# Combination weights by DMA and POOL instead of by TensorE and VectorE, in an attention and mixture-of-experts kernel

## The chip, the cores and the metric

The kernel runs on 1 core of one Trainium2 chip, as one launch. The metric is the device time in microseconds (us), the median of the runs.

## The reference

Eight batches of 512 rows of 128 numbers pass through one layer: a layer norm with modulation, attention with 16 heads of 8 dimensions and a relative position table (plus a linear-attention branch), a residual, a second layer norm, and a mixture of 32 experts with a shared one. The part that the change touches is the combination of experts:

```python
combine = (jax.nn.one_hot(tki, E, dtype=tkw.dtype) * tkw[..., None]).sum(1)   # 8 of 32 experts, per row
g = jax.nn.silu(jnp.einsum('th,eih->tei', h, w_gate))                          # 64 inner units per expert
u = jnp.einsum('th,eih->tei', h, w_up)
routed = jnp.einsum('tei,ehi->th', g * u * combine[:, :, None], w_down)
shared = sg * (h @ sh_up.T) @ sh_down.T
return (routed + shared).reshape(B, S, Hd)
```

## The kernel before, in words

Each engine has its own program, written out by hand; semaphores order them, and each engine works strictly in its own order. The batch loop has two stages.

*Attention* (about 67 us a batch): TensorE makes 64 score tiles and the value products, ACT the exponentials. Beside it the next batch is normalised and projected, and its queries and keys are cut into bf16 pieces.

*After attention* (`after_attend`, about 88 us): 19 slots, `k` = 0 to 18. Three kinds of work are woven into one slot:

- The next batch's lead scores, whose maxima its exponentials need. For group `k` (0 to 15), POOL makes three operands (`group_operands`: L427 the content operand, L431 two table operands) and may do so as soon as group `k-2` is scored. TensorE multiplies four tiles (`lead_scores`, L1014 and L1018). The first tile waits for all operands of the group. ACT copies the tiles out (L501). VectorE takes maxima over keys in the next slot (`group_halves`, L745 and L749), TensorE turns them one slot later as its last product of the slot (`turn_maxima`, L966), and VectorE reduces them (`group_reduce`, L755).
- The expert blocks of the batch before (`feed`), two experts to a block, 16 blocks and the shared one, block `n = k-1`. TensorE makes the gate and up products in three parts each (L1100 to L1102), ACT the silu (L527), VectorE gate times up (`gate_block`, L768). TensorE then spreads the block's two rows of combination weights over 128 partitions by a product with a 0/1 matrix (`spread_block`, L1121), VectorE multiplies it in (`weigh_block`, L776), and TensorE adds the down product of the block before into one PSUM bank (`down_block`, L1131).
- The tail of this batch's attention: heads combined, residual, second norm (POOL does one power of -1/2, `second_norm`, behind the operands of group 4), the router, and three chains of small VectorE instructions (`rank_groups`, `choose_experts`, `weigh_experts`) in slots 5, 6 and 7. They stand between the gate multiply and the weighing of their slot.

VectorE's order within a slot is: half maxima, reduce, gate multiply, a chain if there is one, weighing. TensorE's order is: two lead tiles, gate, a lead tile, up, a lead tile, spread, down, turn.

Six batches (1 to 6) have lead scores and expert blocks in this stage. Batch 0 has no expert blocks and batch 7 no lead scores. Behind batch 7 its own expert blocks follow alone (`feed_last`, the tail).

SP issues all DMAs from one queue, in an order written out by hand. In `one_batch` it loads the next rows, stores the pieces to DRAM, loads this batch's rows again for the residual, loads the pieces back into stacks (`load_stacks`, 30 DMAs, L338 to L345), and at the end of the stage takes the maxima through DRAM (`load_maxima`, L356 to L361), for which the next attention waits. `store_out` follows.

The weights of the experts lie on partitions as three bf16 pieces (L876 to L879), turned by TensorE behind the last slot and copied by ACT (L571).

Of the kernel before, what the change touches and what calls it, by code (L numbers as in the profile page):

```python
# [34 lines left out]
F32 = mybir.dt.float32  # L35
# [6 lines left out]
P = 128  # L42
# [24 lines left out]
NGATED = 2  # L67
# [3 lines left out]
PREP_LINKS, OUT_LINKS = 18, 26  # L71
# [7 lines left out]
def build(nc, a, out):  # L79
    ctx = ExitStack()  # L80
    with ctx:
# [3 lines left out]
        def sem(name):  # L85
# [25 lines left out]
        sel32 = sb("sel32", [3 * E, E])  # L111
        sel = sb("sel", [3 * E, E, I], BF16)
# [42 lines left out]
        gated = spare[:, 6 * S:8 * S].rearrange("p (a q) -> p a q", a=NGATED)  # L155
        silu_g = spare[:, 8 * S:10 * S].rearrange("p (a q) -> p a q", a=2)
        inner = spare[:, 10 * S:12 * S].rearrange("p (a q) -> p a q", a=2)
        y_t = spare[:, 12 * S:13 * S]
# [6 lines left out]
        combine_t = sb("combine_t", [3 * E, S], BF16)  # L165
# [16 lines left out]
        combine_rest = sb("combine_rest", [P, KB, E])  # L182
        combine_pc = sb("combine_pc", [P, KB, 3, E], BF16)
# [18 lines left out]
        max_dram = nc.dram_tensor("max_rows_by_slot", [2, HP, NG, QG], BF16, kind="Internal").ap()  # L202
        lead_dram = nc.dram_tensor("q_lead_rows", [H, D, 2 * NG], BF16, kind="Internal").ap()
# [36 lines left out]
            sem(n) for n in ("logits_done", "sigmoid_done", "combine_done", "combine_turned", "combine_t_done"))  # L240

        gate_mm, up_mm, spread_mm, silu_done, gated_done, inner_done, down_mm = (
            sem(n) for n in ("gate_mm", "up_mm", "spread_mm", "silu_done", "gated_done", "inner_done", "down_mm"))
# [7 lines left out]
                   max_stored]  # L251
# [12 lines left out]
            (b_router[:], a["b_router"].partition_broadcast(P)), (sel32[:], a["sel"]),  # L264
# [31 lines left out]
        def _(sp):  # L296
# [34 lines left out]
            def load_stacks(b):  # L331
                sp.wait_ge(pieces_stored, ONE + 16 * N_STORES * (b + 1))
                sp.nop(nofuse=True)
                sp.wait_ge(scores_b, ONE + KB * NG * b)
                for s in range(2):
                    for r, (pq, _) in enumerate(PIECES):
                        rows = slice(SLOT * s + HD * r, SLOT * s + HD * (r + 1))
                        sp.dma_start(qst[rows, :, s, :], q_dram[0, pq].rearrange("(d a s) q -> s d a q", d=HD, s=2)[s]  # L338
                                     ).then_inc(stacks_in, 16)
                    for r, n, pq, pk in RUNS:  # L340
                        rows = slice(SLOT * s + HD * r, SLOT * s + HD * (r + n))
                        for dst, keys in ((kst, k_dram[0]), (kst_far, k_dram[1])):
                            sp.dma_start(dst[rows], keys[pk:pk + n].rearrange("r (d a s) q -> s (r d) a q", d=HD, s=2)[s]
                                         ).then_inc(stacks_in, 16)
                        sp.dma_start(qrel[rows].rearrange("p h q -> p (h q)"),  # L345
                                     q_dram[1 + s, pq].rearrange("(d h) q -> d (h q)", d=HD).unsqueeze(0).broadcast_to(
                                         [n, HD, H * S])).then_inc(stacks_in, 16)
# [32 lines left out]
            def one_batch(b):  # L380
# [5 lines left out]
                load_stacks(b + 1)  # L386
                load_maxima(b + 1)

            one_batch(0)
            with sp.Fori(1, B - 1) as t:  # L390
                one_batch(t)
                store_out(t - 1)
            load_for_output(B - 1)
            store_out(B - 2)
            store_out(B - 1)
# [4 lines left out]
        def _(pool):  # L400
# [34 lines left out]

            def second_norm(b):
# [28 lines left out]
        def _(act):  # L465
# [37 lines left out]
            def attend(b, prepare_next):  # L503
                for n in range(KB * NG):
                    kb, g, u = n // NG, n % NG, n // UNIT
                    if n % UNIT == 0:

                        act.wait_ge(pv_done, ONE + NU * b + max(u - 1, 0))
                    act.wait_ge(scores_b, ONE + KB * NG * b + n + 1)
# [24 lines left out]
            def after_attend(b, feed, maxima_next):  # L534
# [36 lines left out]
                act.copy(combine_t[:], bank[TAIL_BANK].bitcast(BF16)[0:3 * E, 0:S]).then_inc(combine_t_done, 1)  # L571
# [17 lines left out]
            act.wait_ge(tables_in, 16 * len(table_loads))  # L589
            act.copy(sel[:], sel32[:].unsqueeze(2).broadcast_to([3 * E, E, I])).then_inc(consts_ready, 1)  # L590
# [11 lines left out]
        def _(dve):  # L602
# [161 lines left out]
            def gate_block(f, n):  # L764
                e = (BLK + 1) * f + n
                dve.wait_ge(silu_done, e + 1)
                dve.wait_ge(up_mm, e + 1)
                dve.tensor_tensor(gated[:, n % NGATED, :], bank[5], silu_g[:, n % 2, :],  # L768
                                  ALU.mult).then_inc(gated_done, 1)

            def weigh_block(f, n):
                if n >= 2:
                    dve.wait_ge(down_mm, (BLK + 1) * f + n - 1)
                dve.wait_ge(gated_done, (BLK + 1) * f + n + 1)
                dve.wait_ge(spread_mm, BLK * f + n + 1)
                dve.tensor_tensor(inner[:, n % 2, :], bank[6], gated[:, n % NGATED, :],  # L776
                                  ALU.mult).then_inc(inner_done, 1)
# [22 lines left out]
            def after_attend(b, feed, maxima_next):  # L800
# [67 lines left out]
                def weigh_experts():  # L868
# [37 lines left out]
                for k in range(SLOTS):  # L906
# [12 lines left out]
                    if feed and 0 <= n < BLK:  # L919
                        weigh_block(b - 1, n)  # L920
# [6 lines left out]
            def feed_last(f):  # L927
                for n in range(BLK + 1):
                    gate_block(f, n)
                    if n < BLK:  # L930
                        weigh_block(f, n)
# [26 lines left out]
        def _(pe):  # L958
# [157 lines left out]
            def spread_block(f, n):  # L1116
                if n == 0:
                    pe.wait_ge(combine_t_done, f + 1)
                else:
                    pe.wait_ge(inner_done, BLK * f + n)  # L1120
                pe.matmul(bank[6], sel[:, 2 * n:2 * n + 2, :].rearrange("p e i -> p (e i)"), combine_t[:],  # L1121
                          start=True, stop=True).then_inc(spread_mm, 1)

            def down_block(f, n):
                if n < BLK:
                    pe.wait_ge(inner_done, BLK * f + n + 1)
                    src = inner[:, n % 2, :]
# [9 lines left out]
            def after_attend(b, feed, maxima_next):  # L1137
# [27 lines left out]
                for k in range(SLOTS):  # L1165
# [25 lines left out]
                turn(lambda n: bank[TAIL_BANK].bitcast(BF16)[0:3 * E, P * n:P * (n + 1)],  # L1191
# [110 lines left out]
```

## Time and profile before

| | |
|---|---|
| median of 3 runs | 1383.57 us (1383.1 to 1384.85) |
| profiled execution | 1377.94 us, its span 1376.1 us |
| TensorE products / weight loads busy | 1138.9 us (83%) / 739.7 us (54%) |
| VectorE / ACT busy | 724.4 us (53%) / 756.0 us (55%) |
| POOL busy | 372.0 us (27%) |
| mean granted clock of TensorE | 0.967 |

The profile is that of one execution, and its times are counted from the first instruction. Engines in it: PE is TensorE's products, PEld its weight loads, DVE VectorE, ACT ScalarE, POOL GpSimd, SP the engine that issues DMAs (SPq its queue). `L1121` is line 1121 of the kernel. Products are pipelined: one is shown longer than the time to the next, so the distance of two starts is what counts. Many of the tiles of this stage share the memory of the attention's `probs` and are named so; PSUM banks are all named `ps`.

### The profile page before, as it was taken

The page shows a single profiled execution, that of the slowest core. Times are in us where ns is not written, and L with a number is a line of the kernel's source. Part 1 is how long each engine was busy: PE and PEld are TensorE (multiplying, and loading weights), DVE is VectorE, ACT ScalarE, POOL GpSimd, SP SyncE. Part 2 cuts the span into 40 slices and gives each one's busy share as a digit, 9 for nine tenths or more (in the row PEclk, how much of TensorE's full clock was granted, in tenths as well). Part 3 has the DMA queues.
Part 4 walks back from the last instruction along what each step waited for, and adds up shares of the span by engine and source line. Part 5 has one row for each costly group of instructions (what it writes and reads, how often), then busy time and mean ns, then how long its engine had stood idle before and what let it go on. Part 6 is the DMA issues. An engine that isn't in the chain of part 4 may idle for free. (4 is left out here: it accounts for less than half of the span.)

```text
span 1376.1 us, 37217 instructions
## 1 busy us (share of the span) xinstructions
PE 1138.9 (83%) x14673; PEld 739.7 (54%) x14724; DVE 724.4 (53%) x1575; ACT 756.0 (55%) x1301; POOL 372.0 (27%) x428
## 2 busy tenths in 40 slices
PE   2556966898779989798798988799897987988898
PEld 1325733675457645575456754576455754566455
DVE  7784278226852377335862268523773358601654
ACT  1574665666447655465546664476554655465322
POOL 5681155014412144012420144111440124200000
PEclk9997998899999999999999999999999999999999
DMA  4520241025002230023200250022300242000000
GB/s 162 121 60 10 68 90 33 12 67 102 22 19 68 42 79 4 20 68 69 55 1 21 67 96 27 19 68 38 76 12 20 68 71 54 1 11 11 0 8 8
DMA packets 73627, 63.62 MB, mean 46 GB/s; under 512 B 23793, under 2 KB 71921, under 8 KB 72305
## 3 DMA queue, kind: packets, MB, share of 16 engines
q1 hardware_dynamic: 73456, 61.17, 18.8%
q8 instruction: 129, 2.11, 0.7%
q14 instruction: 42, 0.34, 0.1%
HBM read 42.14 MB, written 19.01 MB: 44 GB/s over the span
## 5 line engine op out<-in xcount | busy, mean ns | idle before, releaser
L501 ACT CAST copied<-ps 128x512 bf16<-128x512 f32 x512 | 283.7, 589 | 208.5 <-PE ps L1018 103.5
L511 ACT ACTIVATE probs<-ps 128x512 f32<-128x512 f32 x512 | 294.1, 598 | 171.4 <-PE ps L1052 142.4
L427 POOL TENSOR_TENSOR content_op<-q_pc,ownb 128x512 bf16<-128x512 bf16 x128 | 140.6, 1098 | 484.2 <-PE ps L1014 262.9
L1052 PE MATMUL ps<-qrel,rel 128*128 128x32 bf16 x5120 | 210.7, 194 | 0.0
L1052 PEld LDWEIGHTS ps<-qrel,rel 128*128 128x128 bf16 x5120 | 182.4, 103 | 0.0
L1045 PE MATMUL ps<-qst,kst 128*128 128x64 bf16 x2560 | 138.2, 200 | 49.5 <-DMA qst<-max_rows_by_slot 30.6
L431 POOL TENSOR_TENSOR rel_op<-lead,ownb 128x256 bf16<-128x256 bf16 x256 | 178.1, 716 | 0.0
L1045 PEld LDWEIGHTS ps<-qst,kst 128*128 128x128 bf16 x2560 | 104.4, 102 | 110.1 <-issue 70.4
L1068 PE MATMUL ps<-probs,v_ones 128*32 128x256 f32 x2048 | 158.6, 390 | 2.7 <-ACT probs L511 1.7
L755 DVE TENSOR_REDUCE col_max<-ps 128x4 bf16<-128x512 bf16 x128 | 89.2, 697 | 101.7 <-PE ps L966 101.7
L1131 PE MATMUL ps<-probs,wd 128*128 128x512 f32 x272 | 140.8, 598 | 1.7 <-DVE probs L768 1.7
L1014 PE MATMUL ps<-content_op,k_pc 128*128 128x512 bf16 x304 | 120.5, 396 | 24.7 <-ACT copied L501 20.4
L527 ACT ACTIVATE probs<-ps 128x512 f32<-128x512 f32 x136 | 81.8, 601 | 97.4 <-PE ps L1102 94.2
L1018 PE MATMUL ps<-rel_op,rel_lead 128*128 128x256 bf16 x640 | 125.4, 279 | 3.8 <-ACT copied L501 2.0
L768 DVE TENSOR_TENSOR probs<-ps,probs 128x512 f32<-128x512 f32 x136 | 93.0, 684 | 44.1 <-PE ps L1102 30.5
L745 DVE TENSOR_TENSOR copied<-copied 128x1024 bf16<-128x1024 bf16 x128 | 102.6, 801 | 4.5 <-ACT copied L501 4.5
L776 DVE TENSOR_TENSOR probs<-ps,probs 128x512 f32<-128x512 f32 x128 | 88.5, 692 | 17.4 <-DVE probs L768 12.7
L1121 PE MATMUL ps<-combine_t,sel 96*128 96x512 bf16 x128 | 49.6, 387 | 55.3 <-DVE probs L776 54.8
L905 DVE COPY probs<-ps 128x512 f32<-128x512 f32 x16 | 10.3, 686 | 149.1 <-PE ps L1068 149.1
L1018 PEld LDWEIGHTS ps<-rel_op,rel_lead 128*128 128x128 bf16 x640 | 64.4, 101 | 43.8 <-issue 4.1
L1014 PEld LDWEIGHTS ps<-content_op,k_pc 128*128 128x128 bf16 x320 | 31.2, 98 | 88.2 <-ACT copied L501 48.1
L1100 PE MATMUL ps<-h_hi,wg_lo 128*128 128x512 f32 x136 | 76.9, 565 | 0.9 <-issue 0.9
(172 smaller groups left out, 1577.6 us busy)
## 6 DMA issues: line engine op xcount, KB each, us to landing
qst<-q_pieces SPq DMA_DIRECT2D x96, 64.0 KB
qrel<-q_pieces SPq DMA_DIRECT2D x16, 384.0 KB
qrel<-q_pieces SPq DMA_DIRECT2D x16, 256.0 KB
q_pieces<-q_pc SPq DMA_DIRECT2D x8, 384.0 KB, 4.4
k_pieces<-k_pc SPq DMA_DIRECT2D x8, 384.0 KB, 4.9
q_pieces<-q_even SPq DMA_DIRECT2D x8, 384.0 KB, 3.6
q_pieces<-q_odd SPq DMA_DIRECT2D x8, 384.0 KB, 4.4
k_pieces<-far_pc SPq DMA_DIRECT2D x8, 384.0 KB, 5.5
```

What stands on the lines that cost most here:

```text
L427: pool.tensor_tensor(content_op[:, g % 2, :].rearrange("p (h q) -> p h q", q=QG), q_pc[:, 0, QG * g:QG * (g + 1)].unsqueeze(1).broadcast_t ...
L431: last = pool.tensor_tensor(rel_op[:, g % 2, 256 * u:256 * (u + 1)].rearrange("p (h i) -> p h i", i=H), lead[:, :, 2 * g + u:2 * g + u + 1 ...
L501: act.copy(copied[:, g % NCOPY, kb, :], bank[(KB * g + kb) % NLEAD]).then_inc(scores_copied, 1)
L511: act.activation(probs[:, u % 2, :, q0:q0 + QG], bank[n % NT].rearrange("p (h q) -> p h q", q=QG), ACT.Exp, scale=SCORE_SCALE).then_inc(ex ...
L745: dve.tensor_tensor(half[:, 0:2, :], half[:, 0:2, :], half[:, 2:4, :], ALU.max).then_inc(half_maxima, 1)
L768: dve.tensor_tensor(gated[:, n % NGATED, :], bank[5], silu_g[:, n % 2, :], ALU.mult).then_inc(gated_done, 1)
L1014: last = pe.matmul(dst, cut(keys[:, 0, :], kb), content_op[:, g % 2, :], start=True, stop=not near(kb, g), skip_group_check=True)
L1018: last = pe.matmul(dst.rearrange("p (h q) -> p h q", q=QG)[:, :, H * u:H * (u + 1)], rel_lead[:, t0:t0 + P], rel_op[:, g % 2, 256 * u:256 ...
L1045: last = pe.matmul(dst[:, 2 * QG * hp:2 * QG * (hp + 1)], cut(keys[:, hp, :], kb), qst[:, hp, :, QG * g:QG * (g + 1)], start=(hp == 0), st ...
L1052: last = pe.matmul(by_query[:, :, j:j + 2], rel[:, t0:t0 + P], qrel[:, :, q0:q0 + 2], start=False, stop=(j == QG - 2), skip_group_check=True)
L1068: last = pe.matmul(ps[32 * j:32 * (j + 1), 4 + c, QU * half:QU * (half + 1)], v_ones[:, kb, 4 * c + j, :], probs[:, u % 2, 4 * c + j, :], ...
L1131: pe.matmul(bank[7], wd[:, n, :], src, start=(n == 0), stop=(n == BLK)).then_inc(down_mm, 1)
```

## The change

The weights stay f32 and are no longer cut into pieces. TensorE turns them, ACT copies them to 32 partitions, and SP stores these to a DRAM buffer of 32 rows. For each block SP loads two of these rows back, each over 64 partitions, into one of three buffers. POOL multiplies gated and spread rows. The spread products, their 0/1 matrix and its set-up are gone. The down product of a block comes two blocks behind. `gated` and `inner` have three buffers instead of two. The loads for the blocks stand among the stack loads of the next batch: three ahead of them, then one behind every two, each (from the fourth on) waiting for the weighing three blocks before. ACT waits in the next attention, ahead of its ninth tile, until the store of the weights is through.

```diff
-NGATED = 2
+NGATED = 3
+NINNER = 3
+NSPREAD = 3
...
+            def store_combine(b):
+                sp.wait_ge(combine_t_done, b + 1)
+                sp.nop(nofuse=True)
+                sp.dma_start(combine_dram, combine_t).then_inc(combine_stored, 16)
+
+            def load_spread(f, n):
+
+                if n == 0:
+                    sp.wait_ge(combine_stored, ONE + 16 * (f + 1))
+                    sp.nop(nofuse=True)
+                    sp.wait_ge(inner_done, ONE + BLK * f)
+                elif n >= NSPREAD:
+                    sp.wait_ge(inner_done, ONE + BLK * f + n - NSPREAD + 1)
+                sp.dma_start(spread[:, n % NSPREAD, :].unsqueeze(1),
+                             combine_dram[2 * n:2 * n + 2].unsqueeze(1).broadcast_to([2, I, S])
+                             ).then_inc(spread_in[n % NSPREAD], 16)
+
+            def load_stacks(b, f=None):
...
+                if f is not None:
+                    for n in range(NSPREAD):
+                        load_spread(f, n)
...
+                def issue(dst, src):
+                    nonlocal issued
+                    sp.dma_start(dst, src).then_inc(stacks_in, 16)
+                    issued += 1
+                    n = NSPREAD - 1 + issued // 2
+                    if f is not None and issued % 2 == 0 and n < BLK:
+                        load_spread(f, n)
...
                 load_maxima(b + 1)
+                store_combine(b)
...
+            def weigh_block(f, n):
+                uses = len(range(n % NSPREAD, BLK, NSPREAD))
+                pool.wait_ge(spread_in[n % NSPREAD], 16 * (uses * f + n // NSPREAD + 1))
+                pool.nop(nofuse=True)
+                if n >= NINNER:
+                    pool.wait_ge(down_mm, (BLK + 1) * f + n - NINNER + 1)
+                    pool.nop(nofuse=True)
+                pool.wait_ge(gated_done, (BLK + 1) * f + n + 1)
+                pool.tensor_tensor(inner[:, n % NINNER, :], gated[:, n % NGATED, :], spread[:, n % NSPREAD, :],
+                                   ALU.mult).then_inc(inner_done, 1)
...
-            with pool.Fori(0, B - 1) as t:
-                first_norm(t + 1)
-                query_copies(t + 1)
-                for g in range(NG):
-                    group_operands(t + 1, g)
-                    if g == SECOND_NORM:
-                        second_norm(t)
-            second_norm(B - 1)
+            def one_batch(b, feed):
+                first_norm(b + 1)
+                query_copies(b + 1)
+                for k in range(SLOTS):
+                    if k < NG:
+                        group_operands(b + 1, k)
+                    if k == SECOND_NORM:
+                        second_norm(b)
+                    if feed and 2 <= k < BLK + 2:
+                        weigh_block(b - 1, k - 2)
...
-                    link(dve.tensor_scalar(combine[:], combine[:], 2.5, None, ALU.mult))
-                    link(dve.tensor_copy(combine_pc[:, :, 0, :], combine[:]))
-                    link(dve.tensor_tensor(combine_rest[:], combine[:], combine_pc[:, :, 0, :], ALU.subtract))
-                    link(dve.tensor_copy(combine_pc[:, :, 1, :], combine_rest[:]))
-                    dve.tensor_tensor(combine_pc[:, :, 2, :], combine_rest[:], combine_pc[:, :, 1, :],
-                                      ALU.subtract).then_inc(combine_done, 1)
+                    dve.tensor_scalar(combine[:], combine[:], 2.5, None, ALU.mult).then_inc(combine_done, 1)
...
                     steps(3 * k + 2)
-                    if feed and 0 <= n < BLK:
-                        weigh_block(b - 1, n)
...
                     steps(3 * k + 2)
-                    if feed and 0 <= n < BLK:
-                        spread_block(b - 1, n)
-                    if feed and 1 <= n <= BLK:
-                        down_block(b - 1, n - 1)
+                    if feed and 2 <= n < BLK + 2:
+                        down_block(b - 1, n - 2)
```

## Rows read from the trace of the kernel before

**Rows 1.** Waits: engine, line <- waited for: us in total, times, longest us.
```profile
PE ps L1121 <- DVE probs L776: 54.8, 27, 3.2
```

**Rows 2.** Timeline, TensorE: start us, us, what, [idle before <- releaser]; the spread waits.
```profile
648.62 0.39 PE L1121 MATMUL ps<-combine_t,sel 96*128 96x512 bf16 x1 [1.52 <-DVE probs L776]
...
666.22 0.39 PE L1121 MATMUL ps<-combine_t,sel 96*128 96x512 bf16 x1 [1.54 <-DVE probs L776]
...
672.74 0.39 PE L1121 MATMUL ps<-combine_t,sel 96*128 96x512 bf16 x1 [2.08 <-DVE probs L776]
...
680.35 0.39 PE L1121 MATMUL ps<-combine_t,sel 96*128 96x512 bf16 x1 [3.17 <-DVE probs L776]
```

**Rows 3.** Timeline, TensorE: slot starts (5, 9, 11, 16) and a spread product.
```profile
655.99 0.38 PE L1014 MATMUL ps<-content_op,k_pc 128*128 128x512 bf16 x1
...
681.87 0.38 PE L1014 MATMUL ps<-content_op,k_pc 128*128 128x512 bf16 x1
...
688.89 0.38 PE L1121 MATMUL ps<-combine_t,sel 96*128 96x512 bf16 x1
689.11 1.02 PE L1131 MATMUL ps<-probs,wd 128*128 128x512 f32 x2
...
690.19 0.38 PE L1014 MATMUL ps<-content_op,far_pc 128*128 128x512 bf16 x1
...
710.82 0.48 PE L1100 MATMUL ps<-h_hi,wg_lo 128*128 128x512 f32 x1
```

**Rows 4.** Timeline, VectorE, around the start of slot 11.
```profile
690.39 0.70 DVE L755 TENSOR_REDUCE col_max<-ps 128x4 bf16<-128x512 bf16 x1 [1.04 <-PE ps L966]
691.00 0.68 DVE L768 TENSOR_TENSOR probs<-ps,probs 128x512 f32<-128x512 f32 x1
...
692.48 0.68 DVE L745 TENSOR_TENSOR copied<-copied 128x1024 bf16<-128x1024 bf16 x1
693.20 0.42 DVE L749 TENSOR_TENSOR key_max<-copied 128x512 bf16<-128x512 bf16 x1
```

**Rows 5.** Timeline, POOL: the operands of groups 9 and 13.
```profile
677.25 1.04 POOL L427 TENSOR_TENSOR content_op<-q_pc,ownb 128x512 bf16<-128x512 bf16 x1 [4.27 <-PE ps L1018]
678.25 1.29 POOL L431 TENSOR_TENSOR rel_op<-lead,ownb 128x256 bf16<-128x256 bf16 x2
...
697.49 1.30 POOL L427 TENSOR_TENSOR content_op<-q_pc,ownb 128x512 bf16<-128x512 bf16 x1 [1.76 <-PE ps L1018]
```

**Rows 6.** Timeline of the first stage, POOL and VectorE.
```profile
96.41 4.79 POOL L451 TENSOR_TENSOR wg_lo<-probs,wg_hi 128x2176 fp32r<-128x2176 f32 x1 [4.88 <-ACT wg_hi L587]
...
98.30 3.45 DVE L628 CAST probs<-probs 128x1024 bf16<-128x1024 f32 x1
...
107.94 0.69 DVE L633 CAST probs<-probs 128x1024 bf16<-128x1024 f32 x1
```

**Rows 7.** Timeline, VectorE, slot 5: a gate multiply, the rank chain's last instruction.
```profile
661.95 0.68 DVE L768 TENSOR_TENSOR probs<-ps,probs 128x512 f32<-128x512 f32 x1
...
665.20 0.16 DVE L849 MATCH_REPLACE8 group_left<-group_top,group_sum 128x12 f32<-128x12 f32 x1
```

**Rows 8.** Last batch: timeline of spreads, and a stretch (us, engines' busy, PEclk, DMA, GB/s).
```profile
1292.36 0.39 PE L1121 MATMUL ps<-combine_t,sel 96*128 96x512 bf16 x1 [2.48 <-DVE probs L776]
...
1302.81 0.39 PE L1121 MATMUL ps<-combine_t,sel 96*128 96x512 bf16 x1
...
1305.30 0.39 PE L1121 MATMUL ps<-combine_t,sel 96*128 96x512 bf16 x1
...
1293.00:1297.00 4.00, 4.00 (x10) 2.49 (x9) 3.15 (x17) 0.60 (x1) 0.00 (x0) 0.57 0.00 0
```

**Rows 9.** SP's issues, timeline; DMA view: kind, count, KB each, median us to landing.
```profile
639.89 12.96 SPq L338 DMA_DIRECT2D qst<-q_pieces  x6
...
661.52 0.47 SPq L345 DMA_DIRECT2D qrel<-q_pieces  x1
...
x_pre<-in_x SPq DMA_DIRECT2D x8, 256.0 KB, 3.5
```

More of the change, by code:

```diff
@@ L110, in build @@
         wd = sb("wd", [P, BLK + 1, P])
-        sel32 = sb("sel32", [3 * E, E])
-        sel = sb("sel", [3 * E, E, I], BF16)
+        spread = sb("spread", [P, NSPREAD, S])
         x_pre = sb("x_pre", [P, KB, D])
@@ L240, in build @@
             sem(n) for n in ("logits_done", "sigmoid_done", "combine_done", "combine_turned", "combine_t_done"))
[L242 to L243 removed]
+        combine_stored = sem("combine_stored")
+        spread_in = [sem(f"spread_in{n}") for n in range(NSPREAD)]
+        gate_mm, up_mm, silu_done, gated_done, inner_done, down_mm = (
+            sem(n) for n in ("gate_mm", "up_mm", "silu_done", "gated_done", "inner_done", "down_mm"))
         y_t_done, y_turned, x2_done, stored = (sem(n) for n in ("y_t_done", "y_turned", "x2_done", "stored"))
@@ L337, in load_stacks @@
                         rows = slice(SLOT * s + HD * r, SLOT * s + HD * (r + 1))
-                        sp.dma_start(qst[rows, :, s, :], q_dram[0, pq].rearrange("(d a s) q -> s d a q", d=HD, s=2)[s]
-                                     ).then_inc(stacks_in, 16)
+                        issue(qst[rows, :, s, :], q_dram[0, pq].rearrange("(d a s) q -> s d a q", d=HD, s=2)[s])
                     for r, n, pq, pk in RUNS:
@@ L342, in load_stacks @@
                         for dst, keys in ((kst, k_dram[0]), (kst_far, k_dram[1])):
[L343 to L347, printed above, removed]
+                            issue(dst[rows], keys[pk:pk + n].rearrange("r (d a s) q -> s (r d) a q", d=HD, s=2)[s])
+                        issue(qrel[rows].rearrange("p h q -> p (h q)"),
+                              q_dram[1 + s, pq].rearrange("(d h) q -> d (h q)", d=HD).unsqueeze(0).broadcast_to(
+                                  [n, HD, H * S]))
+                if issued != N_STACK:
+                    raise ValueError(f"N_STACK is {issued}")
             def load_maxima(b):
@@ L385, in one_batch @@
                 load_for_output(b)
-                load_stacks(b + 1)
+                load_stacks(b + 1, f)
                 load_maxima(b + 1)
+                store_combine(b)
             one_batch(0)
             with sp.Fori(1, B - 1) as t:
-                one_batch(t)
+                one_batch(t, t - 1)
                 store_out(t - 1)
             load_for_output(B - 1)
+            for n in range(BLK):
+                load_spread(B - 2, n)
+            store_combine(B - 1)
             store_out(B - 2)
+            for n in range(BLK):
+                load_spread(B - 1, n)
             store_out(B - 1)
@@ L453, in _ @@
             pool.tensor_tensor(wu_lo[:], wu32, wu_hi[:], ALU.subtract).then_inc(consts_ready, 1)
-            with pool.Fori(0, B - 1) as t:
-                first_norm(t + 1)
-                query_copies(t + 1)
-                for g in range(NG):
-                    group_operands(t + 1, g)
-                    if g == SECOND_NORM:
-                        second_norm(t)
-            second_norm(B - 1)
+            def one_batch(b, feed):
[8 more added lines that the diff above has]
+                        weigh_block(b - 1, k - 2)
+            one_batch(0, False)
+            with pool.Fori(1, B - 1) as t:
+                one_batch(t, True)
+            for k in range(SLOTS):
+                if k == SECOND_NORM:
+                    second_norm(B - 1)
+                if 2 <= k < BLK + 2:
+                    weigh_block(B - 2, k - 2)
+            for n in range(BLK):
+                weigh_block(B - 1, n)
         @block.scalar
```

68 lines of the change are left out of this document (26 added, 42 removed).

## The prediction

> **What bounds the kernel now.** I read the waits first, then the engine timelines of one fed batch (the stretch from 627 to 720 us; six batches have one with both lead scores and expert blocks), then those of the start and the tail.
>
> The spread products (L1121) are short, but TensorE stands still for 54.8 us in front of them, always for the weighing on VectorE (L776) [rows 1]. Four such waits lie in one fed batch, 1.52, 1.54, 2.08 and 3.17 us, 8.3 together [rows 2]: slots in which VectorE does the residual or one of the three routing chains between the gate multiply and the weighing. Elsewhere TensorE sets the pace: seven slots run from 681.87 to 710.82, 4.14 us each, of which the spread product takes 0.22 (688.89 to 689.11) [rows 3]. Without it a slot is 3.92 us of TensorE work. On this view alone the change saves 16 x 0.22 + 8.3 = 11.8 us a fed batch.
>
> **Where the weighing goes.** POOL is to weigh block k-2 in slot k, behind the operands of group k and ahead of those of group k+1, which TensorE needs for its first product of slot k+1. So POOL, until now ahead of TensorE, gets a wait for VectorE in its queue; behind that wait stand the operands, and for them TensorE waits. The wait ends late: VectorE multiplies gate and up of a block only behind the reduce of the same slot, which waits for the maxima turn, TensorE's last product of that slot. The turn is issued by 690.19 [rows 3]; the reduce starts at 690.39, the multiply at 691.00 and ends at 691.69 [rows 4], 1.50 us into the next slot.
>
> No row shows a weighing on POOL. The nearest is its 128x2176 f32 product, 4.79 us [rows 6], or 1.13 us for 512 columns. The ends are 0.68, the product of this size on VectorE [rows 4], and 1.30, the slowest bf16 operand shown [rows 5]. I take 1.13, the same engine and type.
>
> VectorE and POOL also hold each other up. A VectorE cast beside that long POOL product took 3.45 us and ended 0.55 us behind it; alone the cast takes 0.69 [rows 6]. So I count what both do from SBUF one after the other. Once the weighing is off VectorE, its half maxima (L745, 0.68, and L749, 0.42) follow the multiply at once and meet POOL's weighing there. From the turn to the operands of the next slot:
> 1.50 (reduce, multiply) + 0.60 (rest of L745) + 1.13 (weighing) + 0.42 (L749) + 1.00 (content operand) + 1.24 (two table operands; 1.29 with a short hold) [rows 4, 5] = 5.89 us.
> The loop spans two slots (turn of slot k-1, start of k+1, turn of k+1), so a slot takes (5.89 + 3.92)/2 = 4.90 us.
>
> The Trainium skill has a rule that speaks against the change: "SBUF — State Buffer", section "SBUF: two separate sides", says that a GpSimd instruction and a VectorE one with two SBUF inputs take a shared port pair for a whole instruction, and the other is blocked. By it the terms 0.60 and 0.42 stay in the loop; by a shared bandwidth they would shrink towards the second rival below. The cast of rows 6 is on the rule's side, though it is one input, not two.
>
> **A fed batch**, in the times of the one shown:
> - Slots 2 to 4: nothing. The wait of 1.52 us goes, but the normalised rows are late next: second_norm stands on POOL behind a weighing and a set of operands, and TensorE meets the rows when it does now.
> - Slot 5 starts at 655.99 [rows 3]. The multiply of block 2, behind the normalising, ends at about 653.6; + 0.60 + 1.13 + 0.42 + 1.00 + 1.24 gives operands at 658.0: + 2.0 us.
> - Slots 5 to 8, start to start 25.9 us now [rows 3]. The waits of 1.54, 2.08 and 3.17 go; in their place the up products wait for the multiply, which comes after the chains. From the start of slot 5 it is 6.4 us to the multiply of block 4 (6.64 now, a spread less). To the next multiply 8.5: the rank chain 2.8 [rows 7], held by 3.4 of POOL work, then half maxima 1.1, reduce and multiply 1.2. To the third 6.3: a chain like the first, held by one weighing, then the same. To the operands of slot 9 3.8: weighing, a hold, 2.24. Sum 25.0: - 0.9. With no hold I get 21.6, - 4.3.
> - Slots 9 to 15: 28.95 us now. Six starts wait, 6 x 4.90, the last slot runs out in 3.92: 33.3, + 4.4.
> - Slots 16 on: one spread less, - 0.2; the down product added there lies beside the last reduce.
>
> Together + 5.3, six times + 31.8 us.
>
> **The last batch and the tail** have no operands to make, so POOL is free. A block takes TensorE 2.49 us [rows 8], spread included. 16 blocks of the tail and 8 undisturbed ones before it lose 0.22 each: - 5.3. In the other blocks the chains stay in front of the multiply and the up product waits instead of the spread: nothing, within 5 us.
>
> **Costed at nothing.** SP issues 17 more DMAs a batch. A load of the same 256 KB lands in 3.5 us and three buffers give each nearly three slots. SP's stack issues, over at 662.0 now [rows 9], get tied to the weighings and end in slot 14 or 15, some 10 us ahead of the next attention; without that cover TensorE would wait for stacks at its start. Turning f32 weights adds 0.2 us inside the wait for the row maxima, where SP's round trip decides. The selection matrix that ACT no longer copies isn't on the path; VectorE's tables end the first stage.
>
> **Sum.** 31.8 - 5.3 = + 26.5 us on the profiled execution, 1377.94 + 26.5 = 1404.4. It lay 5.6 us under the median of the runs, so the forecast is 1383.57 + 26.5 = 1410.
>
> **Rivals.**
> 1. *POOL is early enough.* Operands are now done at 679.54 for a slot that starts at 681.87 [rows 3, 5], and POOL is 27% busy. If the wait in its queue never reached TensorE, the batch would give back its 11.8 us: 1383.57 - 70.8 - 5.3 = 1307. Against it: even without holds the operands are 4.95 us behind the turn; it decides from 3.92 down. Chance 0.10.
> 2. *The loop holds, the holds don't* (POOL and VectorE overlap). The loop is 1.50 + 0.08 + 1.13 + 1.00 + 1.24 = 4.95, a slot 4.43: slots 9 to 15 + 1.6, slot 5 + 1.0, slots 5 to 8 - 4.3, end - 0.2, the batch - 1.9. With the tail - 16.7: 1367, faster. For it: rows 6 show one long product, not short ones in turn. Chance 0.15.
> 3. *TensorE's clock falls.* After the wait of 2.48 us in the last batch the granted clock was 0.57 over 4 us [rows 8], mostly at the lower level of 1.2 GHz, some 1.7 us lost. Two such pieces a batch would cost 20 us: 1430. Against it: the product behind the 3.17 us of rows 2 took 0.39 us, as ever. Chance 0.14.
> 4. *Spread loads come late* behind stack loads, up to 2.16 us each to issue (12.96 for six) [rows 9]. It binds from 3 x 4.9 - 1.1 = 13.6 us between a weighing and the landing of the load that it frees; two issues and a landing are 8. At 1 us a block: 96 us more, 1506. Chance 0.04.
>
> **How the numbers follow.** The forecast has 0.57; its own range is 1394 to 1426 (the ends of the weighing move it by - 13 and + 5, the chains' slots by 2 us a batch). The range for 8 in 10, 1366 to 1432, takes in the second rival and much of the third. 0.2%, 2.8 us, is about what a measurement of this kernel can tell from no change. Faster: 0.10, 0.13 of the second rival, 0.03 of the forecast's lower tail: 0.26. The same: 0.02 and 0.05: 0.07. Slower: the rest, 0.67.
>
> **What would show it.** Right: no wait at a spread; first lead products of slots 5 to 15 waiting for POOL's table operands, about 0.95 us in the mean; the weighing on POOL just behind the multiply, with L749 at 1 us or more; slots 9 to 15 near 33 us; tail blocks at 2.27 us. Wrong: slots of 3.9 us with operands ready, or POOL waiting for a spread DMA.

## The result and the profile after

The changed kernel takes 1708.7 us (median of 4 runs, 1706.3 to 1714.11), the one before 1383.34 (1378.36 to 1384.85): a ratio of 1.237, 95% interval 1.233 to 1.240. The forecast was 1410, with a range up to 1432: the sign is right, the size is not. The profiled execution has a span of 1704.5 us and a mean granted clock of 0.886.

Line numbers move: the first lead tile is L1063, the down product L1172, the content and table operands L465 and L469, the weighing on POOL L482, the spread load L346, the stack loads L361. First the page of the kernel after: the DMA queue (packets, MB, busy share of 16 engines), and the shares of the span by engine and by line of the chain of work that ended last. Then its waits.

```profile
q1 hardware_dynamic: 90368, 95.23, 18.8%
...
SPq 34%; PE 30%; DMA 20%; POOL 6%; DVE 5%; issue 4%; ACT 2%; POOLq 0%; ACTq 0%; DVEq 0%
SPq L361 29%; DMA spread<-combine_rows 18%; PE ps L1101 9%; PE ps L1094 8%; PE ps L1117 8%; SPq L346 3%; POOL rel_op L469 2%; POOL probs L482 2%; POOL content_op L465 1%; PE ps L1172 1%; PE ps L1031 1%; ACT probs L577 1%; DMA max_rows_by_slot<-max_rows 1%; DMA qst<-max_rows_by_slot 1%; DVE x_pre L717 1%
```

```profile
POOL probs L482 <- DMA spread<-combine_rows: 433.7, 94, 14.9
DVE col_max L819 <- PE ps L1015: 345.7, 99, 11.6
...
PE ps L1063 <- POOL rel_op L469: 173.8, 77, 6.5
...
PE ps L1172 <- POOL probs L482: 123.7, 39, 8.1
```

The wait of [rows 1] is gone, and a larger chain stands in its place: POOL waits 434 us for the loads of the weights, and TensorE for POOL, at the first lead tile (174 us) and at the down product (124 us). On the chain that ended last the spread loads have 18%, and SP, issuing the stack loads that stand between them (L361), has 29%. Yet the DMA engines are busy only 18.8% over the span. Waiting for an idle resource is the thing to explain.

One fed batch of the kernel after: POOL's weighings, and TensorE's first lead tiles of the same slots (they answer to [rows 2, 3]); then SP's issues.

```profile
760.09 1.68 POOL L482 TENSOR_TENSOR probs<-probs,spread 128x512 f32<-128x512 f32 x1 [3.77 <-DMA spread<-combine_rows]
...
770.53 1.26 POOL L482 TENSOR_TENSOR probs<-probs,spread 128x512 f32<-128x512 f32 x1 [5.94 <-DMA spread<-combine_rows]
...
782.76 1.26 POOL L482 TENSOR_TENSOR probs<-probs,spread 128x512 f32<-128x512 f32 x1 [8.15 <-DMA spread<-combine_rows]
```

```profile
764.72 0.60 PE L1063 MATMUL ps<-content_op,far_pc 128*128 128x512 bf16 x1 [3.64 <-POOL rel_op L469]
774.75 0.60 PE L1063 MATMUL ps<-content_op,far_pc 128*128 128x512 bf16 x1 [4.37 <-POOL rel_op L469]
786.35 0.60 PE L1063 MATMUL ps<-content_op,far_pc 128*128 128x512 bf16 x1 [5.84 <-POOL rel_op L469]
```

```profile
713.30 8.00 SPq L361 DMA_DIRECT2D qst<-q_pieces  x2
...
755.43 7.16 SPq L361 DMA_DIRECT2D qrel<-q_pieces  x1
```

A weighing waits 4 to 8 us for its load, the operands stand behind it in POOL's queue, and TensorE waits for them. SP gets slow as well: of the two issues of `qst` shown the first takes 7.27 us and the second 0.69. Of the 96 such issues 45 take over 1 us, where 19 did in the kernel before.

The reason is plainest where nothing else moves: the tail, with POOL's weighings and one stretch (us, busy time of PE, PEld, DVE, ACT, POOL, then PEclk, DMA share, GB/s).

```profile
1616.21 1.26 POOL L482 TENSOR_TENSOR probs<-probs,spread 128x512 f32<-128x512 f32 x1 [14.95 <-DMA spread<-combine_rows]
1621.41 1.26 POOL L482 TENSOR_TENSOR probs<-probs,spread 128x512 f32<-128x512 f32 x1 [3.94 <-DMA spread<-combine_rows]
1626.64 1.26 POOL L482 TENSOR_TENSOR probs<-probs,spread 128x512 f32<-128x512 f32 x1 [3.96 <-DMA spread<-combine_rows]
```

```profile
1620.00:1640.00 20.00, 12.40 (x32) 6.99 (x30) 2.77 (x4) 2.39 (x4) 5.05 (x4) 0.84 0.13 50
```

A block takes 5.2 us, where it took 2.49 [rows 8]. In that time one load of 256 KB comes in: 50 GB/s, while the DMA share is 0.13, just over 2/16. With loads always under way, two engines of sixteen are at work. The trace's records of DMA packets say the same: in this stretch two packets are in flight for 90% of the time, and three for nearly all of the rest. The load has the shape [2, 64, 512]; its outermost (first) dimension is 2. The load taken for its price in [rows 9], `x_pre`, has 128 partitions outermost.

The Trainium skill says so: its page "DMA: Bandwidth & Descriptors", section "Rules for kernel authors", states that the number of engines is set by the slowest dimension of a DMA's patterns that isn't 1, so that an outermost dimension of c below 16, such as a leading broadcast of c copies, keeps the whole DMA on at most c engines. The trace agrees, with 0.13.

Where the time lies, from the distances of the maxima turns (the last product of a slot, slots 2 to 17), from start to start of a turn's last product, in us: the fed batch that makes the lead scores of batch 4. "Rest" runs from the turn of slot 17 to that of slot 2 in the next batch, the attention included. The kernels e1 to e10 are the experiments below.

| kernel | slots 3 to 8 (slot 4) | 9 to 15 | 16, 17 | rest | together |
|---|---|---|---|---|---|
| before | 37.5 (6.1) | 29.2 | 7.4 | 86.9 | 160.9 |
| after | 36.0 (7.3) | 58.7 | 14.2 | 92.4 | 201.3 |
| e1 | 36.0 (7.1) | 34.9 | 6.9 | 84.6 | 162.3 |
| e3 | 38.2 (11.4) | 27.9 | 7.9 | 86.8 | 160.8 |
| e5 | 36.8 (11.4) | 29.7 | 12.2 | 85.1 | 163.7 |
| e7 | 35.6 (10.2) | 29.6 | 6.9 | 89.1 | 161.2 |
| e8 | 31.3 (5.5) | 31.6 | 6.9 | 89.0 | 158.9 |
| e9 | 30.7 (4.3) | 31.6 | 6.9 | 88.9 | 158.1 |

From the last batch's turn of slot 17 to the end it is 176.2 us before, 264.2 after, 174.2 in e1.

### The profile page after: what moved, and what is told of

It is laid out like the page before. It is cut to its first block, busy times and chain, and to the rows that moved or that the text cites. A ratio compares the mean times of both kernels' runs of the same rounds, so it can differ in the third digit from the quotient of the medians.

```text
span 1704.5 us, 37464 instructions
## 1 busy us (share of the span) xinstructions
PE 1232.3 (72%) x14596; PEld 773.0 (45%) x14596; DVE 672.7 (39%) x1415; ACT 758.3 (44%) x1300; POOL 551.9 (32%) x556
## 3 DMA queue, kind: packets, MB, share of 16 engines
q1 hardware_dynamic: 90368, 95.23, 18.8%
## 4 chain that ended last, share of the span: by engine, by line
SPq 34%; PE 30%; DMA 20%; POOL 6%; DVE 5%; issue 4%; ACT 2%; POOLq 0%; ACTq 0%; DVEq 0%
SPq L361 29%; DMA spread<-combine_rows 18%; PE ps L1101 9%; PE ps L1094 8%; PE ps L1117 8%; SPq L346 3%; POOL rel_op L469 2%; POOL probs L482 2%; POOL content_op L465 1%; PE ps L1172 1%; PE ps L1031 1%; ACT probs L577 1%; DMA max_rows_by_slot<-max_rows 1%; DMA qst<-max_rows_by_slot 1%; DVE x_pre L717 1%
## 5 line engine op out<-in xcount | busy, mean ns | idle before, releaser
L482 POOL TENSOR_TENSOR probs<-probs,spread 128x512 f32<-128x512 f32 x128 | 168.3, 1314 | 621.4 <-DMA spread<-combine_rows 433.7
L1172 PE MATMUL ps<-probs,wd 128*128 128x512 f32 x272 | 177.8, 743 | 123.7 <-POOL probs L482 123.7
L465 POOL TENSOR_TENSOR content_op<-q_pc,ownb 128x512 bf16<-128x512 bf16 x128 | 142.2, 1111 | 272.3 <-PE ps L1063 193.2
L819 DVE TENSOR_REDUCE col_max<-ps 128x4 bf16<-128x512 bf16 x128 | 89.1, 696 | 345.7 <-PE ps L1015 345.7
L469 POOL TENSOR_TENSOR rel_op<-lead,ownb 128x256 bf16<-128x256 bf16 x256 | 191.4, 767 | 0.0
L1063 PE MATMUL ps<-content_op,far_pc 128*128 128x512 bf16 x192 | 74.1, 421 | 152.0 <-POOL rel_op L469 149.2
L1063 PE MATMUL ps<-content_op,k_pc 128*128 128x512 bf16 x320 | 140.0, 437 | 57.0 <-ACT copied L563 29.7
L834 DVE TENSOR_TENSOR probs<-ps,probs 128x512 f32<-128x512 f32 x136 | 92.8, 683 | 131.2 <-PE ps L1151 118.6
L1067 PE MATMUL ps<-rel_op,rel_lead 128*128 128x256 bf16 x640 | 137.5, 301 | 0.0
L1172 PEld LDWEIGHTS ps<-probs,wd 128*128 128x128 f32 x272 | 54.2, 233 | 147.1 <-POOL probs L482 141.2
L1063 PEld LDWEIGHTS ps<-content_op,far_pc 128*128 128x128 bf16 x192 | 18.6, 98 | 185.0 <-issue 169.0
L813 DVE TENSOR_TENSOR key_max<-copied 128x512 bf16<-128x512 bf16 x128 | 93.6, 732 | 6.4
L1063 PEld LDWEIGHTS ps<-content_op,k_pc 128*128 128x128 bf16 x320 | 33.2, 104 | 134.6 <-ACT copied L563 82.9
```

Source lines behind the costliest of these rows:

```text
L465: pool.tensor_tensor(content_op[:, g % 2, :].rearrange("p (h q) -> p h q", q=QG), q_pc[:, 0, QG * g:QG * (g + 1)].unsqueeze(1).broadcast_t ...
L469: last = pool.tensor_tensor(rel_op[:, g % 2, 256 * u:256 * (u + 1)].rearrange("p (h i) -> p h i", i=H), lead[:, :, 2 * g + u:2 * g + u + 1 ...
L482: pool.tensor_tensor(inner[:, n % NINNER, :], gated[:, n % NGATED, :], spread[:, n % NSPREAD, :], ALU.mult).then_inc(inner_done, 1)
L1063: last = pe.matmul(dst, cut(keys[:, 0, :], kb), content_op[:, g % 2, :], start=True, stop=not near(kb, g), skip_group_check=True)
L1067: last = pe.matmul(dst.rearrange("p (h q) -> p h q", q=QG)[:, :, H * u:H * (u + 1)], rel_lead[:, t0:t0 + P], rel_op[:, g % 2, 256 * u:256 ...
L1172: pe.matmul(bank[7], wd[:, n, :], src, start=(n == 0), stop=(n == BLK)).then_inc(down_mm, 1)
```

## The experiments

**e1: the load in two DMAs, one for each expert.** Each then has 64 partitions outermost, and the weighing waits for both.

```diff
-sp.dma_start(spread[:, n % NSPREAD, :].unsqueeze(1),
-             combine_dram[2 * n:2 * n + 2].unsqueeze(1).broadcast_to([2, I, S])
-             ).then_inc(spread_in[n % NSPREAD], 16)
+for e in range(2):
+    sp.dma_start(spread[I * e:I * (e + 1), n % NSPREAD, :],
+                 combine_dram[2 * n + e:2 * n + e + 1].broadcast_to([I, S])
+                 ).then_inc(spread_in[n % NSPREAD], 16)
```

> The changed kernel with each block's load split into two DMAs, one per expert: 64 partitions from one row of weights, so that no access pattern has an outermost dimension of two. Theory A (a load with an outermost dimension of two runs on two of the 16 DMA engines: in the tail of the changed kernel the mean DMA share is 0.13 and a load takes 5.2 us): a load lands in 2 to 3.5 us, tail blocks come down from 5.2 to about 2.3 us, POOL's wait for the loads nearly vanishes (433.7 us now), and the time falls to what the prediction had without the DMA, 1385 to 1435 us. Rival B (the place of the loads in SP's one queue, between the stack loads, makes them late): order and waits are unchanged and there are more issues, so the time stays at 1650 to 1720 us. Rival C (64 reads of one DRAM row are slow in themselves): the same rows are read as often, so the time stays above 1600 us.

Measured: 1388.68 us, ratio to before 1.0043 (1.0019 to 1.0067). The same bytes, in twice as many DMAs and in the same places of the queue, take 320 us less, so rivals B and C fall. The price of the load's shape is nearly all of the loss. POOL's wait for the loads and two issues of `qst` on SP, in e1:

```profile
POOL probs L483 <- DMA spread<-combine_rows: 19.2, 5, 9.1
```

```profile
646.56 1.44 SPq L362 DMA_DIRECT2D qst<-q_pieces  x2
```

The wait falls from 433.7 us to 19.2, and only 5 of the 96 `qst` issues still take over 1 us: SP too was slow because of the shape of the loads.

**e2: three loads in all**, ahead of batch 1, and none later; the weights of all other blocks are left out.

> The changed kernel with three spread loads in all, after batch 0, instead of 128; later blocks take whatever lies in the three buffers, so the weights are left out of the computation. POOL's weighing, its place in the queue and its waits for VectorE are unchanged. Theory A and rivals B and C alike: without the loads the 325 us go. What is left shows the cost of the weighing on POOL: by the prediction's loop of two slots (5.9 us plus 0.14 for a weighing of 1.27 instead of 1.13) about 1385 to 1425 us, with first lead products waiting for POOL's table operands by about 1 us a slot; by the rival that POOL is early enough 1300 to 1320 us.

Measured: 1398.18 us, 1.0111 (1.0074 to 1.0148). What it has over e1 lies in one place: ahead of batch 1 SP waits for the three loads, and from batch 0's turn of slot 17 to batch 1's turn of slot 2 it is 97.2 us instead of 83.9; the end, without its loads, gives 3 us back. Fed batches are those of e1 (turns of slots 2 to 17 span 77.8 us in both, in the batch of the table). So loads on all engines cost a fed batch of e1 nothing.

**e3: e1, but in slot k POOL weighs block k-3 instead of k-2**, so that VectorE's multiply is always through.

> The kernel of e1_per_expert with POOL weighing a block one slot later, behind the operands of group k for block k-3, so that its gate multiply is long done when POOL comes to it. If the place in POOL's queue costs what the prediction says (a wait for VectorE ahead of the next operands), TensorE's waits for POOL's operands nearly go and the time is 50 to 90 us under e1_per_expert, some 1310 to 1350 us. If the place costs nothing it equals e1_per_expert within 0.5%. If it is not the place but the holding of POOL and VectorE by each other, the gain is at most 30 us.

Measured: 1381.97 us, 0.9991 (0.9967 to 1.0014): level with before, short of what was expected. Slots 9 to 15 do fall, to 27.9 us, but slot 4 rises to 11 us and the last slots stand for late loads, as this weighing in slot 17 (POOL, timeline):

```profile
556.67 1.26 POOL L483 TENSOR_TENSOR probs<-probs,spread 128x512 f32<-128x512 f32 x1 [7.82 <-DMA spread<-combine_rows]
```

**e4: each of e1's two loads with an outermost dimension of 4.**

```diff
...
-sp.dma_start(spread[I * e:I * (e + 1), n % NSPREAD, :],
-             combine_dram[2 * n + e:2 * n + e + 1].broadcast_to([I, S])
+sp.dma_start(spread[I * e:I * (e + 1), n % NSPREAD, :].unsqueeze(1),
+             combine_dram[2 * n + e:2 * n + e + 1].unsqueeze(1).broadcast_to([1, I, S])[0]
+             .rearrange("(c i) q -> c i q", c=4)
...
```

> The kernel of e1_per_expert with each of the two DMAs of a block written as four parts of 16 partitions on the DRAM side. If the outermost dimension sets the number of DMA engines (theory A) and the pattern is kept as written, the loads run on four engines: in the tail a DMA share of about 0.25 of which a block needs 2.6 us, tail blocks of 2.6 to 3 us, and a time between the changed kernel and e1_per_expert, 1430 to 1560 us. If the pattern is merged again on the way, it equals e1_per_expert. Rivals B and C: no difference from e1_per_expert in either case.

Measured: 1429.75 us (one run), between e1 and after. The stretch and two weighings of the tail, in e4 and then in e1:

```profile
1390.00:1410.00 20.00, 19.42 (x64) 11.31 (x63) 5.53 (x8) 4.56 (x9) 9.86 (x8) 1.00 0.26 101
```

```profile
1385.63 1.28 POOL L484 TENSOR_TENSOR probs<-probs,spread 128x512 f32<-128x512 f32 x1 [1.33 <-DMA spread<-combine_rows]
1388.29 1.29 POOL L484 TENSOR_TENSOR probs<-probs,spread 128x512 f32<-128x512 f32 x1 [1.38 <-DMA spread<-combine_rows]
```

```profile
1360.00:1380.00 20.00, 20.00 (x73) 13.45 (x72) 6.23 (x9) 5.24 (x10) 11.49 (x10) 1.00 0.32 100
```

```profile
1347.03 1.29 POOL L483 TENSOR_TENSOR probs<-probs,spread 128x512 f32<-128x512 f32 x1 [9.15 <-DMA spread<-combine_rows]
...
1365.72 1.29 POOL L483 TENSOR_TENSOR probs<-probs,spread 128x512 f32<-128x512 f32 x1 [0.95 <-PE ps L1173]
1367.94 1.29 POOL L483 TENSOR_TENSOR probs<-probs,spread 128x512 f32<-128x512 f32 x1 [0.94 <-PE ps L1173]
```

An outermost dimension of 4 gives a share of 0.26, 101 GB/s and some 2.6 us a block: half the time of 2. By the packet records four are in flight for 80% of e4's stretch and five for 19%; in e1's there are up to 16. That is the engine count at work, not the bytes or the number of DMAs. In e1 a block takes 2.24 us and POOL waits for the down product instead: TensorE is the bound again.

**e5: VectorE weighs instead of POOL**, from the same buffers, straight behind the gate multiply; otherwise e1.

> The kernel changed with the spread load in two DMAs (e1), but VectorE does the weighing from the spread buffer, straight behind the gate multiply and ahead of the routing chains; POOL only makes operands again. Nothing of the computation is left out. Theory A (what is left of the cost in e1 is the loop over POOL: turn, gate multiply, weighing, half maxima, operands): slots 9 to 15 of a fed batch fall from 34.9 us in e1 to 7 x 3.9 = 27.4; the slots with chains stay within 1 us of e1's 24.3, since VectorE does 0.68 more a block and is held less; the rest as in e1. So 6 x 7.5 = 45 us off e1's 1388.7: 1335 to 1355. Rival D (what is left comes from the way of the weights through DRAM, with spread loads late behind stack loads, not from POOL): the time stays within 1380 to 1400. Rival E (VectorE becomes the bound, 0.68 us more in each slot of about 2.9 us of VectorE work plus chains): slots 9 to 15 still under 4.1 us but the chain slots 0.7 us longer each, 1350 to 1365.

Measured: 1393.81 us, 1.0087 (1.0045 to 1.013). The time is that of rival D, and each of A and D holds a part: slots 9 to 15 fall from 34.9 to 29.7 us (the third chain still holds the first of them, 6.1 us), so it is POOL's loop that they cost in e1. But slot 17 takes 5.2 us more, for a late load, and slot 4 takes 4.4 more, of which slots 3 and 5 to 8 give 3.6 back. Slot 17 first: the chain of waits (start us, us, engine and line), and VectorE's weighing.

```profile
703.84 0.51 SPq L347
704.40 14.38 DMA spread<-combine_rows
```

```profile
718.80 0.69 DVE L827 TENSOR_TENSOR probs<-probs,spread 128x512 f32<-128x512 f32 x1 [4.15 <-DMA spread<-combine_rows]
```

A load of 128 KB that lands in 3.0 us as a rule took 14.4. Slot 4: TensorE's turn of the normalised rows in the kernel before, then in e5, and the stretch behind it in e5.

```profile
652.09 0.66 PE L966 MATMUL ps<-ident,probs 128*128 128x128 f32 x4 [1.13 <-DVE probs L653]
```

```profile
655.81 1.12 PE L1012 MATMUL ps<-ident,probs 128*128 128x128 f32 x4 [4.04 <-DVE probs L701]
```

```profile
655.00:661.00 6.00, 5.19 (x15) 3.48 (x16) 3.67 (x7) 2.10 (x4) 0.52 (x2) 0.50 0.14 47
```

TensorE comes to this turn 5.1 us behind the turn of slot 2, since slot 3 no longer waits for a weighing; in the kernel before it was 6.8. The normalise ends 9.1 us behind it instead of 7.9, its four instructions stretched from 1.77 to 2.51 us beside POOL's operands. So TensorE stands 4.04 us where it stood 1.13. Behind the pause the granted clock is 0.50, the lower level of 1.2 GHz, for 6 us: by an estimate from this half speed some 3 us more.

**e6: e3 without a weighing in slot 4** (slot 5 weighs two blocks), to see if POOL's weighing stretches the normalise.

> The kernel of e3 (POOL weighs block k-3 in slot k, behind the operands of that group, so that it need not wait for VectorE), but with no weighing in slot 4, where POOL makes the second norm; slot 5 weighs two blocks. Nothing of the computation is left out. Theory A (in e3 the weighing behind the second norm ran beside VectorE's normalise and stretched it, and with it the wait of TensorE in slot 4): slot 4 falls from 10.1 to 11.4 us back to about 7, so 6 x 4 = 24 us less than e3's 1382: 1352 to 1365. Rival F (the operands of group 5, which then follow the second norm at once, stretch the normalise just as the weighing did): 1375 to 1385.

Measured: 1380.47 us, 0.9996 (0.9967 to 1.0025). Slot 4 stays at 9.9 to 11.4 us and the four normalise instructions at 3.47 us, where e3 has 3.48: rival F holds, POOL's operands do it as well as its weighing.

**e7: e5 with one DMA for each copy in `qrel`.** These stack loads, as old as the kernel before, also have an outermost dimension of 2 or 3.

```diff
-issue(qrel[rows].rearrange("p h q -> p (h q)"),
-      q_dram[1 + s, pq].rearrange("(d h) q -> d (h q)", d=HD).unsqueeze(0).broadcast_to(
-          [n, HD, H * S]))
+for j in range(r, r + n):
+    issue(qrel[SLOT * s + HD * j:SLOT * s + HD * (j + 1)].rearrange("p h q -> p (h q)"),
+          q_dram[1 + s, pq].rearrange("(d h) q -> d (h q)", d=HD))
...
```

> The kernel of e5 with the qrel loads, which fill two or three copies of a stack with one DMA (outermost dimension 2 or 3), written as one DMA for each copy. Nothing of the computation is left out. In e5 the last two spread loads of a batch land 11 to 15 us after their issue, and the last slot takes 8.7 to 9.2 us instead of 3.4. Theory G (the qrel loads lie on two or three of the 16 DMA engines, as the changed kernel's spread load does, and the parts of a spread load that these engines carry stand behind them): the last slot falls to about 3.5 us, 6 x 5.4 = 32 us less than e5's 1393.8, 1355 to 1368. Rival H (the queue is full of bytes, the DMA share was 0.9 there, and the load waits for all of them): the last slot stays at 8 us or more, 1385 to 1398.

Measured: 1379.67 us, 0.9998 (0.9979 to 1.0017). Slot 17 is 3.4 us in every batch, as theory G has it, so the late loads came from `qrel` in its old shape. And none of SP's `qst` issues takes over 1 us any more. But only 14 us of the expected 32 arrive: the rest of a batch grows from 85.1 to 89.1 us. The stack loads now run on behind slot 17 (from 714 to 722 us the DMA share is 0.64, where e5 has 0.21), the maxima go through DRAM behind them, 8.4 us from SP's store to its load where e5 takes 3.7, and the next attention waits. Why the same bytes take longer as more loads was not settled. A copy has 8 partitions outermost, and of this queue's 16 KB packets, which only `qrel` has, eight are in flight for 48% of the time from 706 to 722 us, where in e5 it is three for 47%: the split loads do not use all engines either.

**e8: e7 with the users of the second norm one slot later.**

```diff
-PE_AT = dict(context=1, comb=4, attn=5, attn_turn=7, h2=13, route=16)
-ACT_AT = dict(comb=4, attn=5, h2=13, route=16)
-DVE_AT = dict(comb=1, hand=3, residual=8, norm=10, rank=17, choose=20, weigh=23)
+PE_AT = dict(context=1, comb=4, attn=5, attn_turn=7, h2=16, route=19)
+ACT_AT = dict(comb=4, attn=5, h2=16, route=19)
+DVE_AT = dict(comb=1, hand=3, residual=8, norm=11, rank=20, choose=23, weigh=26)
```

> e7 with the second norm's consumers one slot later: normalise behind the weighing of its slot, the turn of the normalised rows at the start of slot 5, the routing chains a slot later. Nothing of the computation is left out. In e5 TensorE stands 4.0 us in slot 4 for the normalised rows, and the granted clock is then 0.50 for some 6 us: 11.4 us for this slot, where before takes 6.06. Theory I (the pause is what costs, and through it the clock): slot 4 falls to 5 to 7 us, the clock stays at 1.00 there, 6 x 5 = 30 us less than e7: 1322 to 1345, which would beat both kernels. Rival J (the pause only moves to the slot where the rows are now awaited, or to a gate multiply behind the normalise): no gain beyond 6 us on e7.

Measured: 1361.66 us, 0.986 (0.981 to 0.991), the fastest of all. Slot 4 is 5.5 us. The same turn, and the stretch around it:

```profile
650.74 0.66 PE L1012 MATMUL ps<-ident,probs 128*128 128x128 f32 x4 [0.42 <-DVE probs L701]
```

```profile
645.00:657.00 12.00, 9.56 (x53) 5.46 (x52) 11.66 (x18) 6.62 (x13) 8.45 (x10) 1.00 0.39 102
```

The pause is 0.42 us and the clock 1.00. The gain on e7 is 18 us, not 30: later slots give part of it back, 6.3 instead of 4.9 us in slot 5 and 6.1 instead of 4.0 in slot 10.

**e9: e3 with the edits of e7 and e8**, so with POOL weighing.

> e3 (POOL weighs, block k-3 in slot k, spread load in two DMAs) with the qrel loads of e7 and the later norm of e8: what the change could have been worth with POOL doing the weighing. Nothing of the computation is left out. Theory: late loads and the pause in slot 4 were all that kept e3 at 1382; without them the late slots at 3.4 us (2 to 4 us less a batch) and slot 4 at 6 to 7 us: 1335 to 1355. Rival: POOL's weighings stretch VectorE's chains and the normalise by more than their 1.3 us each, and it stays above 1365.

Measured: 1370.01 us, 0.9918 (0.9891 to 0.9946). Fed batches are as short as in e8; in the profile e9's end is longer, 178.8 us behind the last turn against 173.3.

**e10: the kernel before with e8's later norm alone.**

> The kernel before with nothing but the later norm of e8. Nothing of the computation is left out. It tells how much of a gain in e8 comes from the schedule alone: in the kernel before TensorE waits only 1.1 us for the normalised rows and the clock stays at 1.00, so 1372 to 1388; if it gains as much as e8 does on e7 (30 us), the gain has nothing to do with the change.

Measured: 1379.01 us, 0.9987 (0.9964 to 1.001). The schedule alone gains nothing that the runs can tell; it pays in e8, where TensorE comes early.

## Why the prediction was wrong, and where it was right

**The step that failed** is the price of the load, under "Costed at nothing": "A load of the same 256 KB lands in 3.5 us and three buffers give each nearly three slots." The row was of another shape. Measured, this shape occupies two engines for 5.2 us (e4's occupies four for 2.6), and three buffers do not help where each slot of 4.9 us wants one such load. What else needs these engines waits too: SP's issues here, and whole spread loads behind `qrel` in e5. From turn to turn over five batches, after takes 1009.0 us and e1 814.1: 39.0 us more a batch, 195 in all. The sixth takes 33 more up to its turn of slot 17, and from there to the end it is 90 more (264.2 against 174.2); ahead of them after is 2 us shorter. Together 316, the difference of the two profiled spans (1704.5 and 1388.1), against 320 between the medians.

Rival 4 had the right place, POOL waiting for a spread DMA, and was named as what would prove the forecast wrong. But its price, 1 us a block, was assumed, and its chance of 0.04 went by issues of 2.16 us and the same 3.5 us; measured, slots 9 to 15 took 4.2 us more each. The 2.16 was a mean: of the six issues of [rows 9] four take 0.64 or 0.65 us, one 3.36 and one 6.82.

The trace of before shows no landing time for a load of such a shape, but it does hold the price. After SP's last stack load was issued (661.52 [rows 9]) the DMA engines go on past 680 us, and for 69% of the stretch below two packets of `qrel` are in flight. The stretch, in the form of [rows 8] with all engines:

```profile
672.00:680.00 8.00, 4.43 (x23) 2.42 (x23) 7.39 (x16) 2.73 (x5) 3.27 (x5) 1.00 0.12 46
```

A share of 0.12 and 46 GB/s is what the tail of after shows, and at that rate 256 KB take 5.7 us. The shape stood in the diff: `broadcast_to([2, I, S])`.

**What was left of the forecast can be read in e1**, where the load has its assumed price. It comes to +0.43% (0.19 to 0.67), some 6 us, where the sum was +26.5: the mechanism was right in the loop, and the chains, the rest of the batch and the end of the kernel each came out otherwise.

- *The loop over POOL: right.* The operands of a slot in e1, VectorE, POOL and TensorE in one loop:

```profile
695.42 0.70 DVE L820 TENSOR_REDUCE col_max<-ps 128x4 bf16<-128x512 bf16 x1 [2.40 <-PE ps L1016]
696.03 0.68 DVE L835 TENSOR_TENSOR probs<-ps,probs 128x512 f32<-128x512 f32 x1
696.62 0.68 DVE L810 TENSOR_TENSOR copied<-copied 128x1024 bf16<-128x1024 bf16 x1
697.34 1.39 DVE L814 TENSOR_TENSOR key_max<-copied 128x512 bf16<-128x512 bf16 x1
```

```profile
696.79 1.66 POOL L483 TENSOR_TENSOR probs<-probs,spread 128x512 f32<-128x512 f32 x1 [1.67 <-DVE probs L835]
698.40 1.22 POOL L466 TENSOR_TENSOR content_op<-q_pc,ownb 128x512 bf16<-128x512 bf16 x1
699.59 1.23 POOL L470 TENSOR_TENSOR rel_op<-lead,ownb 128x256 bf16<-128x256 bf16 x2
```

```profile
700.95 0.60 PE L1064 MATMUL ps<-content_op,far_pc 128*128 128x512 bf16 x2 [1.50 <-POOL rel_op L470]
```

  From the reduce to the operands it is 5.40 us, 5.60 with the 0.20 between turn and reduce of [rows 3, 4]; forecast 5.89. In slots 11 to 14 the turns come alternately after 4.07 and 5.48 us, a pair in 9.55, where the loop over two slots was to give 9.81. Slots 9 to 15 cost 5.7 us all the same, forecast 4.4: slots 9 and 10, just behind the chains, take 5.81 and 5.88. Rival 1 (POOL early enough) falls with this, and e3 shows its condition: with the weighing a slot later they take 27.9 us.
- *The weighing:* 1.29 us alone, 1.66 beside the half maxima; forecast 1.13, with 0.68 to 1.30 as ends. The key maxima beside it take 1.39 us instead of 0.42. VectorE and POOL do hold each other up, nearly one after the other as forecast: the weighing ends 1.15 us behind the first half maxima and the key maxima 0.28 behind the weighing, each 0.14 less than alone. From the multiply's end to that of the key maxima it is 2.02 us, forecast 0.60 + 1.13 + 0.42 = 2.15. But the operands did not wait for the key maxima; the content operand ran beside their end and took 1.22 us.
- *The chains' slots: over-sized.* Slots 3 to 8 cost 1.5 us less than before; forecast +2.0 for slot 5 and -0.9 for slots 5 to 8, so +1.1. Holds were charged there in full; without any it was +1.0 and -4.3. The truth lies between, nearer to rival 2.
- *The rest of the batch: not in the sum.* It gives back 2.3 us in e1: 1.1 from the end of the attention to the turn of slot 2, where a down product and two spread products no longer lie, and 1.3 in the attention, for which no run shows the cause.
- *The tail:* 2.24 us a block, forecast 2.27. But the first weights of the tail now come through DRAM, and POOL waits 9.15 us for them (1347.03 above): 2 us won instead of 5.3.
- *The clock (rival 3):* it did fall, to 0.886 over after, as an effect of the waits there. In e3, e5 and e6 it is a cost of its own, in slot 4, where no rival had it.

The better version is e8: spread loads on all engines, VectorE weighing, `qrel` apart and the norm a slot later, 1361.66 us, 1.4% (0.9 to 1.9) below the kernel before.

Open: whether what slots 5 and 10 give back in e8 can be had too, and whether its stack loads can end earlier without making spread loads late; neither was tried.

## What to carry to other kernels

Price a DMA by a row of its own shape, not of its size: look at the outermost dimension of both sides, above all in a broadcast, and hold a low DMA share beside long DMA waits for a sign that few engines carry it. When a wait is removed, ask what the engine reaches next and how long it will stand there: behind a pause of 4 us TensorE ran at half its clock for another 6.

## What the runs showed of the hardware

- A load with 2 outermost ran at 50 GB/s and a share of 0.13, with 4 at 101 and 0.26. With 64 outermost the share beside TensorE-bound blocks was 0.32 at 100 GB/s, so the same rate shows as different shares.
- A spread load of all engines took 14.4 us instead of 3.0 when `qrel` loads of an outermost 2 and 3 were under way, at 129 GB/s in all.
- SP's own issues slow down when the loads before them are confined to few engines. Of 96 issues of `qst`, 45 take over 1 us in after (up to 7.27), 19 in the kernel before, 5 in e1 and none in e7, which has neither the spread nor the `qrel` loads in their old shape.
- The f32 product of 128x512 takes POOL 1.29 us from SBUF, and VectorE 0.69 (e5).
